# A shifted-window transformer block over image strips: one strip a unit, and two strips of neighbouring images a unit

### What does this kernel compute?

```python
import jax, jax.numpy as jnp
# x: (16, 192, 56, 56) f32; DIM 192, HEADS 6, HD 32, WS 7, N 49, SHIFT 3, HID 768
def _ln(x, g, b):
    mu = x.mean(-1, keepdims=True)
    var = ((x - mu) ** 2).mean(-1, keepdims=True)
    return (x - mu) * jax.lax.rsqrt(var + EPS) * g + b

x = jnp.transpose(x, (0, 2, 3, 1))
shortcut = x
xn = _ln(x, norm1_g, norm1_b)
xs = jnp.roll(xn, (-SHIFT, -SHIFT), axis=(1, 2))
xw = xs.reshape(B, H // WS, WS, W // WS, WS, C).transpose(0, 1, 3, 2, 4, 5).reshape(-1, N, C)
qkv = (xw @ qkv_w.T + qkv_b).reshape(-1, N, 3, HEADS, HD)
q, k, v = (qkv[:, :, 0], qkv[:, :, 1], qkv[:, :, 2])
attn = jnp.einsum('bnhd,bmhd->bhnm', q * SCALE, k)
attn = attn + rpb[None]                       # rpb_table gathered to (6, 49, 49)
attn = attn.reshape(B, nW, HEADS, N, N) + mask[None, :, None]
attn = jax.nn.softmax(attn.reshape(-1, HEADS, N, N), axis=-1)
out = jnp.einsum('bhnm,bmhd->bnhd', attn, v).reshape(-1, N, C)
out = out @ proj_w.T + proj_b
out = out.reshape(B, H // WS, W // WS, WS, WS, C).transpose(0, 1, 3, 2, 4, 5).reshape(B, H, W, C)
out = jnp.roll(out, (SHIFT, SHIFT), axis=(1, 2))
x = shortcut + out
h = _ln(x, norm2_g, norm2_b)
h = jax.nn.gelu(h @ fc1_w.T + fc1_b, approximate=False)
h = h @ fc2_w.T + fc2_b
x = jnp.transpose(x + h, (0, 3, 1, 2))
```

### What does the change do?

The unit becomes two strips at the same rows of two neighbouring images (`par` 0 and 1), 64 pairs in all. The 128-channel tiles exist once for each strip; the 64-channel tiles hold one image on partitions 0 to 63 and the other on 64 to 127, with 392 columns, so that their instructions are half as many for a strip and twice as wide. Raster tiles of x and of the output, the normalised tiles, q, k, v, the turned probabilities and the hidden tiles exist twice. A strip's seven rows move in one transfer per tile and column part (two in the last row of strips), so a pair moves in 8 transfers each way (16 in the last row). The loops of SyncE are unrolled, and one iteration of every engine covers a pair in a new order. `ORDER` has 58 entries in place of 32, with new banks. Statistics, the inverse deviation and the softmax keep their tile sizes and their counts for a strip; the tables are loaded once each per iteration, so once for two strips.

```diff
-STRIPS = B * ROWS                       # 128
-PLAIN = B * (ROWS - 1)
+PAIRS = B * ROWS // 2                   # 64
+PLAIN = B * (ROWS - 1) // 2
...
-        xa = [sb(f"xa{i}", [CA, WS, W]) for i in range(2)]
-        xb = [sb(f"xb{i}", [128, WS, HALFW]) for i in range(2)]
+        xa = [[sb(f"xa{i}{j}", [CA, WS, W]) for j in range(2)] for i in range(2)]
+        xb = [sb(f"xb{i}", [128, WS, W]) for i in range(2)]
...
-        h_hi, h_lo = sb("h_hi", [128, HT, T], f16), sb("h_lo", [128, HT, T], f16)
-        out_a, out_b = sb("out_a", [CA, WS, W]), sb("out_b", [128, WS, HALFW])
+        h_hi = [sb(f"h_hi{i}", [128, HT, T], f16) for i in range(2)]
+        h_lo = [sb(f"h_lo{i}", [128, HT, T], f16) for i in range(2)]
+        out_a = [[sb(f"out_a{i}{j}", [CA, WS, W]) for j in range(2)] for i in range(2)]
+        out_b = [sb(f"out_b{i}", [128, WS, W]) for i in range(2)]
...
+            def moves(tensor, a, b_, s):
+                i, b = s // (B // 2), s % (B // 2) * 2
+                bands = ((WS * i + SHIFT, WS, 0),) if i < ROWS - 1 else (
+                    (WS * i + SHIFT, WS - SHIFT, 0), (0, SHIFT, WS - SHIFT))
+                for par in range(2):
+                    for row, rows, at in bands:
+                        r = slice(at, at + rows)
+                        for c0, c1, tile in ((0, CA, a[par]), (CA, C, b_[side(par)])):
+                            image = tensor[b + par, c0:c1, row * W:(row + rows) * W].rearrange(
+                                "c (r w) -> c r w", w=W)
+                            yield image[:, :, SHIFT:W], tile[:, r, 0:CUT]
+                            yield image[:, :, 0:SHIFT], tile[:, r, CUT:W]
...
+            load(0)
+            load(1)
+            for s in range(PAIRS + 2):
+                if s + 2 < PAIRS:
+                    sp.wait_ge(xw_ready, 3 * s + 3)
+                    load(s + 2)
+                if s >= 2:
+                    sp.wait_ge(out_ready, 3 * (s - 2) + 3)
+                    store(s - 2)
...
             def contract_b(m):
-                wait_bank("f2", 1, m)
+                wait_bank("r", 2, m)
+                alone(pe, passed_pe)
                 for j in range(HT):
                     cols = slice(C * j + CA, C * j + C)
                     for n, (w2, hh) in enumerate(((w2_hi, h_hi), (w2_hi, h_lo), (w2_lo, h_hi))):
-                        for half in range(2):
-                            last = nc.tensor.matmul(bank("f2", 1)[CB * half:CB * half + CB, 0:TH],
-                                                    w2[:, cols],
-                                                    hh[:, j, TH * half:TH * half + TH],
-                                                    start=j == 0 and n == 0,
+                        for par in range(2):
+                            last = nc.tensor.matmul(bank("r", 2)[side(par), 0:T], w2[:, cols],
+                                                    hh[par][:, j, :], start=j == 0 and n == 0,
                                                     stop=j == HT - 1 and n == 2)
                 last.then_inc(f2_full, 1)
...
             def attended_hi(u, par):
+                act.wait_ge(o_full, 2 * u + par + 1)
+                wait(act, pj_full, 3 * u)
...
-                for half in range(2):
-                    rows, cols = (slice(d * half, d * half + d) for d in (CB, TH))
-                    act.activation(o3[rows, cols], bank("o", half)[rows, TH:T], ID,
-                                   bias=bias[rows, BVB:BVB + 1]).then_inc(o_hi, 1)
+                rows = side(par)
+                act.activation(o3[par][rows, :].rearrange("p (b n) -> p b n", b=2),
+                               ps[rows, first:first + 2, TH:T], ID, bias=bias[rows, BVB:BVB + 1]
+                               ).then_inc(o_hi, 1)
...
             def hidden_hi(m, i):
+                par, j = i // HT, i % HT
+                dve.wait_ge(gelu_done, 2 * HT * m + i + 1)
+                wait(dve, f2_full, 3 * m)
+                dve.tensor_copy(h_hi[par][:, j, :], gelu[:, j, :]).then_inc(hh_done, 1)
...
-            for t in range(0, STRIPS + 4):
+            for t in range(0, PAIRS + 3):
                 iteration(t, t % 2)
```

More of the change, by code:

```diff
@@ L274, in _ @@
         def _(sp):
[L275 to L288, removed]
@@ L308, in row_of_strips @@
[L308 to L317, removed]
@@ new lines, in scores @@
+            def scores(t, i):
+                first, second = ((0, 1), (2, 3), (4, 5))[i // 2]
+                if i % 2 == 0:
+                    if i == 2:
+                        pe.wait_ge(ql_hi, 2 * t + 2)
+                        pe.wait_ge(ql_lo, 2 * t + 2)
+                    pe.wait_ge(qk_hi, 4 * t + (2 if i == 0 else 4))
+                    pe.wait_ge(qk_lo, 4 * t + (2 if i == 0 else 4))
+                    wait_bank("s", first, t)
+                    wait_bank("s", second, t)
+                    alone(pe, passed_pe)
+                for w in range(NPAIR * (i % 2), NPAIR * (i % 2) + NPAIR):
+                    for product in range(3):
+                        one = window_scores(first, w, product)
+                        two = window_scores(second, w, product)
+                if i % 2 == 1:
+                    one.then_inc(s_full, 1)
+                    two.then_inc(s_full, 1)
@@ new lines, in turn_probs, with attend @@
+            def turn_probs(u, i):
+                par, g = i // NPAIR, i % NPAIR
+                pe.wait_ge(p_ready, 2 * PH * u + PH * par + PH)
+                wait_bank("pt", i, u)
+                for p in range(PH):
+                    last = nc.tensor.transpose(bank("pt", i)[:, 128 * p:128 * p + 128],
+                                               probs[:, par, p, g], ident_sb[:, :])
+                last.then_inc(pt_full, 1)
+            def attend(u, i):
+                par, g = i // NPAIR, i % NPAIR
+                if g == 0:
+                    pe.wait_ge(v_hi_done, 4 * u + 2 * par + 2)
+                    pe.wait_ge(v_lo_done, 4 * u + 2 * par + 2)
+                    for half in range(2):
+                        wait_bank("o", 2 * par + half, u)
+                pe.wait_ge(pt_hi, 8 * u + i + 1)
+                pe.wait_ge(pt_lo, 8 * u + i + 1)
+                alone(pe, passed_pe)
+                hi, lo, pt_hi_, pt_lo_ = (a[par] for a in (v_hi, v_lo, pt_hi_sb, pt_lo_sb))
@@ L675, in normed_hi_1 @@
-            def normed_hi_1(t):
-                act.wait_ge(nt_full, 2 * t + 1)
-                wait(act, qk_full, 3 * t)
-                wait(act, v_full, 2 * t)
-                act.copy(in_order(xna_hi), halves(bank("nt", 0)[:, 0:T])).then_inc(xn_hi, 1)
-                act.wait_ge(nt_full, 2 * t + 2)
-                for half in range(2):
-                    rows = slice(CB * half, CB * half + CB)
-                    act.copy(xn3[rows, :, half, 0:N],
-                             windows(bank("nt", 1)[rows, 0:TH])).then_inc(xn_hi, 1)
@@ L714, in normed_hi_2 @@
-            def normed_hi_2(u):
-                act.wait_ge(n2_full, 2 * u + 1)
-                wait(act, f1_full, HT * u)
-                act.copy(x2a_hi[:, :], bank("n2", 0)[:, 0:T]).then_inc(x2_hi, 1)
-                act.wait_ge(n2_full, 2 * u + 2)
-                for half in range(2):
-                    rows = slice(CB * half, CB * half + CB)
-                    act.copy(x23[rows, TH * half:TH * half + TH],
-                             bank("n2", 1)[rows, 0:TH]).then_inc(x2_hi, 1)
@@ new lines, in normed_hi_1 @@
+            def normed_hi_1(t, i):
+                act.wait_ge(nt_full, 3 * t + i + 1)
+                wait(act, qk_full, 4 * t)
+                wait(act, ql_full, 2 * t)
+                wait(act, v_full, 4 * t)
+                if i == 0:
+                    for par in range(2):
+                        act.copy(in_order(xn3[par][side(par)]), halves(bank("nt", 0)[side(par), 0:T])
+                                 ).then_inc(xn_hi, 1)
+                else:
+                    act.copy(in_order(xna_hi[i - 1]), halves(bank("nt", i)[:, 0:T])
+                             ).then_inc(xn_hi, 1)
@@ L790, in _ @@
+                if has(t):
+                    load_table(t, 0)
+                if has(m):
+                    normalise_2(m, 2)
+                    normalise_2(m, 3)
+            for t in range(0, PAIRS + 3):
                 iteration(t, t % 2)
@@ new lines, in mean_variance_2, with probs_lo, attended_lo @@
+            def mean_variance_2(u, h):
+                mean_variance(u, h, stats2, mv2, stat2_chain, aggr2)
+            def probs_lo(u, i):
+                par, g = i // NPAIR, i % NPAIR
+                dve.wait_ge(pt_hi, 8 * u + i + 1)
+                dve.tensor_tensor(pt_lo_sb[par][:, g, :, :], by_head(bank("pt", i)),
+                                  pt_hi_sb[par][:, g, :, :], ALU.subtract).then_inc(pt_lo, 1)
+            def attended_lo(u, par):
+                dve.wait_ge(o_hi, 4 * u + 2 * par + 2)
+                first, rows, other = BANK["o", 2 * par], side(par), side(1 - par)
```

(80 more changed lines are left out.)

1090 lines of the change are left out of this document (597 added, 493 removed), and 17 rows, old and new, of the table ORDER.

### What does the profiler show before the change?

The page is one execution under the profiler, slowest core; times in us unless marked ns, Lnnn a source line. Parts: engine busy times, 40 slices in busy tenths (PEclk is TensorE's granted clock), DMA queues, the critical chain, the costliest instruction groups (busy, mean ns, idle before and its releaser), DMA issues.

```text
span 3334.6 us, 154729 instructions
## 1 busy us (share of the span) xinstructions
PE 3043.9 (91%) x60592; PEld 2116.8 (63%) x60592; DVE 2680.7 (80%) x7717; ACT 2350.4 (70%) x5123; POOL 1944.9 (58%) x2953
## 2 busy tenths in 40 slices
PE   3899999999999999999999999999999999999997
PEld 3566666666666666666666666666666666666665
DVE  4787888887888888888878888888888888888885
ACT  2677767776767776776777677777677767767774
POOL 1465566565656656665655665666565566556654
PEclk9999999999999999999999999999999999999999
DMA  2121221221222122121212212212222221222121
GB/s 46 16 28 25 28 28 25 28 28 25 26 28 27 25 27 28 25 28 25 28 25 28 28 25 28 28 25 28 27 26 26 27 28 24 28 26 27 25 28 17
DMA packets 848648, 89.20 MB, mean 27 GB/s; under 512 B 846704, under 2 KB 847536, under 8 KB 847984
## 3 DMA queue, kind: packets, MB, share of 16 engines
q1 hardware_dynamic: 843776, 77.23, 19.2%
q10 hardware_dynamic: 4208, 2.48, 0.3%
HBM read 41.01 MB, written 38.54 MB: 24 GB/s over the span
## 4 chain that ended last, share of the span: by engine, by line
PE 48%; DVE 24%; POOL 15%; issue 8%; ACT 4%; ACTq 1%; DVEq 0%; DMA 0%; POOLq 0%
PE ps L330 26%; PE ps L351 6%; PE ps L472 6%; POOL rstd L1061 6%; PE ps L494 5%; POOL logits L1111 5%; DVE stats L839 4%; DVE x L898 3%; POOL h_lo L1105 3%; DVE row_sum L938 3%; ACT expd L734 2%; DVE logits L926 2%; DVE x_a L966 2%; DVE row_max L933 2%; DVE v_lo_sb L917 2%
## 5 line engine op out<-in xcount | busy, mean ns | idle before, releaser
L727 ACT ACTIVATE gelu<-ps,bias 128x392 f32<-128x392 f32 x768 | 451.7, 588 | 673.7 <-PE ps L330 666.0
L1105 POOL TENSOR_TENSOR h_lo<-gelu,h_hi 128x392 f16<-128x392 f32 x384 | 356.8, 929 | 911.8 <-DVE h_hi L956 911.5
L1111 POOL TENSOR_TENSOR logits<-logits,row_max 128x392 f32<-128x392 f32 x384 | 318.0, 842 | 213.8 <-DVE row_max L933 213.8
L864 DVE TENSOR_TENSOR pt_lo_sb<-ps,pt_hi_sb 128x294 f16<-128x294 f32 x512 | 224.8, 460 | 234.8 <-ACT pt_hi_sb L661 230.9
L1118 POOL TENSOR_TENSOR probs<-expd,row_inv 128x392 f32<-128x392 f32 x384 | 318.5, 844 | 126.4 <-DVE row_inv L943 126.4
L1061 POOL TENSOR_TENSOR rstd<-var,power_sb 98x4 f32<-98x4 f32 x256 | 345.2, 1348 | 20.0
L740 ACT ACT_TABLE_LOAD x256 | 328.4, 1283 | 25.7 <-issue 21.3
L330 PE MATMUL ps<-x2a_hi,wa_hi 128*128 128x392 f16 x768 | 258.2, 336 | 78.0 <-DVE x L898 75.8
L839 DVE BATCH_NORM_STATS2 stats<-ps 98x6 f32<-98x192 f32 x1024 | 316.3, 349 | 12.9 <-PE ps L375 12.8
L956 DVE CAST h_hi<-gelu 128x392 f16<-128x392 f32 x768 | 262.7, 356 | 24.5 <-ACT gelu L727 19.4
L539 PE MATMUL ps<-h_hi,w_hi 128*128 128x392 f16 x768 | 251.9, 328 | 19.3 <-POOL h_lo L1105 14.8
(11 more groups left out here) (170 smaller groups left out, 10600.2 us busy)
## 6 DMA issues: line engine op xcount, KB each, us to landing
xa<-in_x SPq DMA_DIRECT2D x128, 106.0 KB
out_dram<-out_a SPq DMA_DIRECT2D x128, 106.0 KB
xa<-in_x SPq DMA_DIRECT2D x128, 79.5 KB
out_dram<-out_a SPq DMA_DIRECT2D x128, 79.5 KB
xb<-in_x SPq DMA_DIRECT2D x128, 28.0 KB
out_dram<-out_b SPq DMA_DIRECT2D x128, 28.0 KB
xb<-in_x SPq DMA_DIRECT2D x128, 25.0 KB
out_dram<-out_b SPq DMA_DIRECT2D x128, 25.0 KB
```

The costliest lines, as they stand in the source:

```text
L727: act.activation(gelu[:, j, :], bank("f1", j)[:, 0:T], ACT.Gelu, bias=bias[:, BF1 + j:BF1 + j + 1], scale=1.0 / W_SCALE).then_inc(gelu_don ...
L1105: pool.tensor_tensor(h_lo[:, j, :], gelu[:, j, :], h_hi[:, j, :], ALU.subtract).then_inc(h_odd, 1)
L1111: pool.tensor_tensor(rows, rows, row_max[:, p, :].unsqueeze(2) .to_broadcast([128, NW, N]), ALU.subtract).then_inc(s_shifted, 1)
```

### How long did it take before?

| | before |
|---|---|
| median of 3 runs | 3332.74 us |
| profiled execution: time | 3336.34 us |
| profiled execution: span | 3334.6 us |
| TensorE busy (PE) | 3043.9 us, 91%, 60592 products |
| its weight loads (PEld, overlapped) | 2116.8 us, 63% |
| VectorE (DVE) | 2680.7 us, 80%, 7717 instructions |
| ScalarE (ACT) | 2350.4 us, 70%, 5123 instructions |
| ACT_TABLE_LOAD, of it | 328.4 us, 256 of 1283 ns |
| GpSimd (POOL) | 1944.9 us, 58%, 2953 instructions |
| x and output transfers (q1) | 843776 packets, 77.23 MB, 19.2% of 16 engines |
| mean granted TensorE clock | 0.99 |

### What happened to the run time?

The edit saved 2.5% of the run time.

The kernel after takes 3245.38 us (median of four, 3244.67 to 3267.03) against 3333.56 us (median of four) before on the same chip: a ratio of 0.9753, with a 95% interval of 0.9712 to 0.9793. On one of the chips of the experiments it takes 3207.8 us against 3317.3 us, a ratio of 0.9678 (0.9651 to 0.9705). Every run counted in this document is in the fast state.

The account below looks back on a forecast made before the run. The prediction took TensorE to bound the kernel: 3333 us, minus 95 us of idle time, minus 13 us for small instructions, plus 30 us at the ends, gave 3255 us, with a range of 3165 to 3355 us.

Parts of the forecast that it names:

- The idle time: TensorE's waits for x23, before the output projection and in the contraction: 75% of 126 us should go, about -95 us.
- twice as much work of other stages lies between a producer and its reader: New order of the engines: the reason given why 75% of TensorE's 126 us of waits should go.
- VectorE has slack: VectorE, with fewer short subtractions, was said to have slack, making the saving on TensorE's waits likelier; no size of its own.
- the first term: The saving on TensorE's idle time, about -95 us.
- 128 tables fewer: ScalarE was to load 128 tables fewer, making the saving on TensorE's waits likelier; no time of its own.
- The small instructions: TensorE's half-width products, as in contract_b, already cost what their columns cost; merging saves perhaps 0.1 us a strip, -13 us.
- The ends: Filling and draining at the kernel's start and end: units twice as long, tail still three iterations deep, +30 us.
- The strongest way to be slower: TensorE's fixed order meets unready results, 3 us in each of 64 units: about 3416 us; slower by over 0.2%: 0.21.

### Why was the prediction right in the time and only partly in the sum?

The measured 3245.38 us lies 10 us under the predicted 3255 us, but the largest gain stood in none of its terms, and the errors cancelled. The prediction took 95 us from TensorE's waits and gave 30 us back at the two ends, so 65 us less idle time, and it gave TensorE's own work 13 us. Measured in the profiled executions, idle time fell by 10.5 us, the ends included, and busy time by 81.3 us. That the sum fits is luck. Which waits would go, and that the kernel gets faster, was read rightly.

The main cause. Every result is still computed, but TensorE is busy for 81.3 us less, and with two strips in each round of the engines a saving on TensorE reaches the end. Of the 81.3 us, 66 to 69 us are 698 changes of the array's shape fewer. Such a change is one between products that use the whole array and products that use 64 columns or 32 or 49 rows or columns of it; the trace counts 1787 before and 1089 after, each 93 to 98 ns beyond the columns in the steps from product to product. That such a change is paid was tested: five small full-array products put between the 64-column products of each pair, 640 changes, made the kernel after 56.4 us slower than the same five products with 64 columns, 88 ns each. With them TensorE was busy for 52.0 us more. Another 16 us are contract_a, the first part of the second product of the MLP, which fell from 398.3 to 382.4 us from start to start. That is no work, but the old wait for h_lo, the low part of the hidden tiles: the product before it is counted as busy to its end. With the inverse deviation shortened in the kernel before, this wait vanished and contract_a took 382.1 us there as well. New waits elsewhere took most of these 16 us back in the same way.

Why it needed the pairs. In the kernel before, TensorE's time bought next to nothing: 512 changes of shape more kept TensorE busy for 55.8 us more and cost 11 us, as its wait for VectorE's x23, the low part of the second norm, shrank by 60.5 us; 256 fewer, by moving one fc1 group (the first product of the MLP) ahead of queries_keys_45, the query and key products of 64 columns, made it 28 us slower, as other waits grew. What paced it was a round passed once per strip: from TensorE through VectorE's statistics, GpSimd's inverse deviation and ScalarE's normalisation back to TensorE. With GpSimd's power of 1348 ns in it replaced by a product of 535 ns the kernel before was 45 us faster. With two strips to a round the same shortening, 0.81 us an instruction, is worth 27 us, though the two figures are hardly further apart than the noise. How the gain divides between the relaxed round and the cheaper TensorE order can't be told apart by these runs, as each needs the other: no kernel was made with pairs and the old number of changes of shape in otherwise equal places.

The idle time. The prediction took 126 us of waits for three named results and expected 75% of them, 95 us, to go. It read the three right: 75.8 us for x23, 35.2 us before the output projection and 14.8 us for h_lo fell to about nothing. It failed at the step "twice as much work of other stages lies between a producer and its reader": the same order gave other readers less room, and TensorE's idle time fell by 10.5 us only. The largest new wait, 62.7 us for k_lo, the low part of the keys, arises where the new order uses a PSUM bank again before VectorE has read it. What makes VectorE so late there is a cause that the prediction left out. VectorE's subtractions for h_lo and its casts for h_hi take 783 and 464 ns in the mean on the chip of the experiments, and took 565 and 356 ns before the change. They now run beside GpSimd's operations on 128x392 tiles, which they hardly did before. With GpSimd's h_lo replaced by a power on four columns that takes no less time, the kernel took 3148.43 us instead of 3207.8 us, the subtractions took 557 ns, and the wait for k_lo was 2.5 us. So 59 us of the expected gain were given back there. The sentence that VectorE has slack, which only makes the first term likelier, was wrong for this reason: it has 637 instructions fewer and is busy 34.2 us longer. The "128 tables fewer" for ScalarE beside it didn't come either: the trace has 254 table loads, against 259 before.

The small instructions. 13 us were forecast for merging half-width products, on the reading that they run two at a time at the price of their columns. That held: with all of them split again the kernel after took 8.6 us more, about as much as the noise. What this term left out, and the sum with it, stands at the borders of these products, not in them: the changes of shape, 66 us and more, five times as large. The rows that it used, 1.71 us for 36 products, show only the inside of a section.

The ends. 30 us were added for longer filling and draining. The first 200 us of TensorE hold 6.3 us less work than before and the last 100 us 3.4 us less, so about 10 us, an estimate from busy times: the term was three times too large.

The strongest way to be slower was that the fixed order would make TensorE meet results that aren't ready, 3 us in each of 64 units. New waits did appear, 62.7 + 27.3 + 12.4 = 102 us, 1.6 us a unit, half of that price and less than the old waits and the work that went. That risk was named rightly, and it took back most of the 95 us.

### What carries over to other kernels?

Count the changes between full-array and partial-array sections in TensorE's order; each cost about 90 ns here where TensorE set the pace, so put sections of one kind side by side. But first see whether the engine sets the pace: in the kernel before, fewer changes gave nothing while a round of the engines set the period. Two units of work to a round, with a new order, gave 88 to 110 us here; shortening one instruction of the round by 0.81 us gave 45 us. When VectorE and GpSimd both work on large SBUF tiles, look at the spread of one instruction's durations after every reordering, since a new order can put them on top of each other.

### What did the runs show of the hardware?

VectorE and GpSimd. In the kernel after, VectorE's 384 subtractions for h_lo fall in two groups, and what parts them is which engine started first. These are counts and quartiles in ns, worked out from the starts and ends in the trace:

```
VectorE's h_lo starts while GpSimd is in      count   25%   50%   75%
nothing                                         130   548   556   558
nothing; GpSimd starts its row maxima in it      62   555   556   557
nothing; GpSimd starts its own h_lo in it        61   553   554   555
subtraction of the row maxima, 128x392           63  1199  1200  1201
subtraction for its own h_lo, 128x392            63  1285  1287  1289
addition of the bias to x_a, 128x392              5  1201  1203  1206
```

It is no sharing. Where VectorE was first, it took its own time, 568 ns at most in 253 cases. Where GpSimd was already at work on a large tile, VectorE took 1198 to 1295 ns in all 131 cases and ended some 424 ns after GpSimd did. The Trainium skill, in "SBUF — State Buffer", section "SBUF: two separate sides", describes the pair of ports that the two share as an exclusive lock, which goes to whichever of the two starts first, and which a VectorE operation with two SBUF inputs takes as well against a GpSimd operation that reads SBUF. The trace agrees for this one, whose inputs gelu and h_hi both lie there. It doesn't hold for every operation of GpSimd: in the kernel with the power on 128x4 elements, 127 of VectorE's h_lo began while that power ran, and took 550 to 560 ns. GpSimd pays too: its h_lo takes 1005 ns, 929 ns before.

Pauses for instructions. Both kernels have pauses of TensorE in the middle of a section, with no wait in the program, put down to "issue". Waits of TensorE before the change and after it (line waited for: us in total, times, longest):

```profile
PE ps L434 <- issue: 51.1, 29, 2.6
```

```profile
PE ps L500 <- issue: 33.4, 15, 3.3
```

They come mostly in the scores before and in attend after, where products are shortest. Between 200 and 3100 us those over 0.6 us are 50 with 69 us before and 28 with 46 us after. Of those over 1.3 us all 28 before end 2.4 to 3.0 us after a transfer of 16 KB of the instruction queue began, and 12 of 13 after end 2.3 to 3.1 us after one; the whole kernel before has 494 such transfers. That they wait for code is inferred from this timing and wasn't tested.

TensorE's clock. Windows in the kernel before around one such pause (us, PE busy, PEld, DVE, ACT, POOL, PEclk, DMA share, GB/s):

```profile
1170.00:1176.00 6.00, 5.63 (x157) 3.49 (x142) 4.64 (x11) 3.24 (x8) 2.62 (x5) 1.00 0.31 42
1176.00:1178.20 2.20, 0.00 (x0) 0.00 (x0) 0.09 (x1) 0.00 (x0) 0.78 (x2) 0.88 0.18 12
1178.40:1181.50 3.10, 3.10 (x20) 2.23 (x15) 2.57 (x10) 0.05 (x1) 0.84 (x1) 0.56 0.32 37
1182.00:1188.00 6.00, 6.00 (x93) 4.34 (x92) 5.72 (x18) 5.40 (x13) 5.33 (x8) 1.00 0.06 6
```

TensorE stood still for 2.2 us, in which the granted clock fell. In the next 3.1 us it was granted 0.56 of its clock in the mean, mostly the 1.2 GHz level, while it worked without a gap, and then the full 2.4 GHz again. At the lower level its products of 392 columns start every 330 ns, against 166 ns at the upper one:

```profile
1179.74 0.53 PE L330 MATMUL ps<-x2a_hi,wa_hi 128*128 128x392 f16 x1
1180.07 0.53 PE L330 MATMUL ps<-x2a_lo,wa_hi 128*128 128x392 f16 x1
1180.40 0.53 PE L330 MATMUL ps<-x2a_hi,wa_lo 128*128 128x392 f16 x1
```

So such a pause can cost more than its length, but needn't: between 200 and 3100 us, 10 of the 28 pauses over 1.3 us before the change have a stretch at the lower level beginning next to their end, the other 18 none. Over the whole span the clock was at the lower level for 70 us before and 99 us after.
